# Distance attention: ScalarE copies the normed rows of the last batch row after the copies of the turned rows

**Profiler page.** The page is one execution under the profiler, slowest core; times in us unless marked ns, Lnnn a source line. Parts: engine busy times, 40 slices in busy tenths (PEclk is TensorE's granted clock), DMA queues, the critical chain, the costliest instruction groups (busy, mean ns, idle before and its releaser), DMA issues. The chain is left out here.

```text
span 4094.5 us, 85796 instructions
## 1 busy us (share of the span) xinstructions
PE 3559.4 (87%) x26342; PEld 3165.0 (77%) x26342; DVE 2741.4 (67%) x6596; ACT 2287.8 (56%) x5806; POOL 1241.3 (30%) x1873
## 2 busy tenths in 40 slices
PE   0299999999999978999999997899576298999989
PEld 0288889888888876777777775899454198999989
DVE  8677777777777775666666665666465644666566
ACT  0288888888888864555555554666344033444433
POOL 1144444444444330222222222222453171000044
PEclk9999999999999988999999998999788599999999
DMA  3633333333333320000000000555110021333333
GB/s 97 149 91 90 90 90 90 86 93 88 91 89 89 86 73 1 7 10 12 12 6 12 12 11 13 195 191 181 44 40 18 21 60 47 112 119 119 95 109 92
DMA packets 195192, 299.67 MB, mean 73 GB/s; under 512 B 29060, under 2 KB 130469, under 8 KB 194099
## 3 DMA queue, kind: packets, MB, share of 16 engines
q0 software_dynamic: 76800, 168.33, 15.7%
q1 hardware_dynamic: 116434, 129.99, 10.3%
q10 hardware_dynamic: 1888, 0.54, 0.1%
HBM read 123.45 MB, written 94.63 MB: 53 GB/s over the span
## 5 line engine op out<-in xcount | busy, mean ns | idle before, releaser
L633 ACT ACTIVATE lat_prob<-lring,lat_neg_max 96x96 f32<-96x96 f32 (+2 forms) x795 | 276.0, 414 | 391.5 <-DVE lat_neg_max L666 391.5
L492 POOL TENSOR_SCALAR attn_prob<-attn_prob,attn_inv_sum 96x288 f32<-96x288 f32 x259 | 259.4, 1002 | 734.6 <-DVE attn_inv_sum L511 734.5
L461 ACT ACTIVATE attn_prob<-ring,attn_neg_max 96x288 f32<-96x288 f32 x777 | 375.0, 488 | 117.9 <-DVE attn_neg_max L505 116.2
L666 DVE TENSOR_REDUCE lat_neg_max<-lring 96x1 f32<-96x96 f32 (+2 forms) x795 | 235.3, 347 | 152.1 <-PE lring L589 150.2
L505 DVE TENSOR_REDUCE attn_neg_max<-ring 96x1 f32<-96x288 f32 x777 | 305.9, 445 | 9.1 <-PE ring L419 2.5
L606 PE MATMUL lat_p_o<-lat_prob_t,lv 96*32 96x288 f32 (+2 forms) x1578 | 306.5, 331 | 0.0
L925 POOL DMA_DIRECT2D k_t<-k_of_pair x524 | 274.6, 531 | 77.4 <-DVE k_of_pair L1108 43.8
L419 PE MATMUL ring<-k_t,q_t 128*96 128x288 f32 x1554 | 273.3, 310 | 5.0 <-DVE q_t L1108 2.2
L1967 ACT ACTIVATE ex_act<-ex_p_g 128x384 f32<-128x384 f32 (+1 forms) x256 | 123.5, 482 | 274.4 <-PE ex_p_u L126 191.2
L588 PE MATMUL lring<-lk_t,lq_t 128*96 128x96 f32 (+2 forms) x1590 | 265.4, 292 | 7.3 <-DVE arr_logits L1663 4.1
L115 ACT ACTIVATE attn_prob_t<-attn_p_t 96x864 fp32r<-96x864 f32 x257 | 228.3, 888 | 72.5 <-PE attn_p_t L432 70.0
(11 more groups left out here) (472 smaller groups left out, 11458.9 us busy)
## 6 DMA issues: line engine op xcount, KB each, us to landing
k_t<-k_of_pair POOLq DMA_DIRECT2D x524, 144.0 KB, 3.0
xs<-zero_rows SPq DMA_DIRECT2D x64, 640.0 KB, 3.3
ex_raw<-in_L_ffn_ew POOLq DMA_DIRECT2D x48, 512.0 KB, 4.1
ex_x<-xs SPq DMA_DIRECT2D x32, 384.0 KB, 5.7
ys<-ex_y SPq DMA_DIRECT2D x32, 384.0 KB, 2.6
ex_x<-xs SPq DMA_DIRECT2D x32, 360.0 KB, 5.4
ys<-ex_y SPq DMA_DIRECT2D x32, 360.0 KB, 4.5
sh_x<-rows SPq DMA_DIRECT2D x32, 288.0 KB, 3.5
```

What stands on the lines that cost most here:

```text
L461: act.activation(self.prob[:, hd % 2, j], self.scores(hd, j), ACT.Exp, bias=self.neg_max[:, hd % 2, j:j + 1], accum_out=self.row_sum[:, hd ...
L492: pool.tensor_scalar(p, p, self.inv_sum[:, hd % 2, 2:3], None, ALU.mult).then_inc(self.scaled2.sem, 1)
L633: act.activation(self.prob[:, hd % 2, self.row[j]:self.row[j] + TR * (j + 1)], self.place(hd, j), ACT.Exp, bias=self.neg_max[:, hd % 2, j: ...
```

**Timings so far.**

| what | value |
| --- | --- |
| time, median of 3 runs | 4098.86 us (4090.39 to 4113.7) |
| time of the profiled execution | 4096.12 us |
| span of its trace | 4094.5 us |
| TensorE (PE) busy | 3559.4 us, 87% |
| VectorE (DVE) busy | 2741.4 us, 67% |
| ScalarE (ACT) busy | 2287.8 us, 56% |
| GpSimd (POOL) busy | 1241.3 us, 30% |
| first and last copy of `xc` into `rows` start at | 2940.6 and 3155.0 us |

**Reference program.**

```python
def _layernorm(x, axis=-1, eps=1e-05): ...

def _L1_attn_ref(x, U):                       # x: 16 x 288 x 256, U: 256 x 32
    y = jnp.einsum('btd,dr->btr', x, U)
    n = jnp.sum(y * y, axis=-1)
    cross = jnp.einsum('btr,bjr->btj', y, y)
    dist_sq = n[:, :, None] + n[:, None, :] - 2.0 * cross
    attn = jax.nn.softmax(-dist_sq, axis=-1)
    return jnp.einsum('btj,bjd->btd', attn, x)
...
h = h + _L0_ffn_ref(_layernorm(h, axis=-1), ...)   # the mixture of experts ahead of it
h = h + _L1_attn_ref(_layernorm(h, axis=-1), L1_attn_U)
h = h + _L1_ffn_ref(_layernorm(h, axis=-1), ...)   # routed by the logits that this stage makes
```

**Patch.** ScalarE's lap does `project(b + 1)` first and `keep_c(b - 1)` after it. Nothing else is changed: the operations, their tiles, their semaphores and the order on the other engines stay.

```diff
             def lap(b):
+                if has(b, 1):
+                    project(b + 1)
                 if later(b):
                     keep_c(b - 1)
                 if has(b, 1):
-                    project(b + 1)
                     if has(b, 2):
                         keep_x(b + 2)
                     act.wait_ge(inv_done.sem, at_batch(b)(inv_done, 1))
```

**After the run.** Change in run time: -0.26%.

The changed kernel took 4091.2 us (median of 22 runs, 4085.22 to 4113.15), and the kernel before, run beside it, 4104.79 us (median of 22). The ratio is 0.9974, with a 95% interval of 0.9962 to 0.9987: faster by 5 to 16 us.

A forecast was written before the change was run, and what follows sets the result against it. Two loops share the distance stage's lap of about 15 us: ScalarE's wait for normed rows, and the gather loop. About 5 us from six laps plus about 3 us after the last gather, off 4098.86, gave 4091 us, range 4080 to 4103.

The forecast's parts named there:

- ScalarE's wait for the normed rows: Distance stage, head of ScalarE's lap: 51.0 us over 12 laps; the turned rows' copies, some 3.2 us late, would lose this delay.
- a second loop right below the first: Distance stage: add, inverse deviation and gather into one buffer would take most of the gain; VectorE already waits 3.8 us.
- The floor of the lap: Distance stage, gather loop: a lap can't fall below about 14.95 us, which the change doesn't touch.
- The gain of the twelve laps: Distance stage: every second lap loses some 0.84 us, the others nearly nothing; about six such laps, 5 us.
- The tail: Distance stage after the last gather: one lap still has the full delay and can lose about 3 us.
- The moved copy: ScalarE, ahead of the exponentials: the 0.84 us copy of normed rows about fits the wait for maxima, 12.3 us over 12 laps.
- the way to a slower kernel: Distance stage: the copy delays the exponentials by 0.84 us in 14 laps, the projection gains nothing; about 4111 us.
- The sum: Whole kernel: the gains of the laps and the last lap together, some 8 us of 4098.86, or 0.2%.

**Why the prediction was right, and where its terms missed.**

The time fell inside the range. The change took ScalarE's wait for the normed rows away (51.0 to 5.3 us over 12 laps), but the stage became only 5.6 us shorter. The main cause is the one that was forecast, a second loop right below the first: VectorE adds the gathered rows of the experts, GpSimd takes the inverse deviation and issues six gathers into the one buffer, and VectorE waits until they have landed. That takes 14.9 us a lap whatever the order of ScalarE's copies. VectorE's wait for the gathered rows rose from 3.8 to 53.7 us over the same laps.

Four kernels show it, by the time of twelve laps (from VectorE's add for batch row 3 to that for row 15). With the gather as it is, the new order took 179.5 us and the old one 182.9 us, 3.4 us apart. With the gather issued in two halves, so that it starts earlier, the new order took 148.8 us (4061.0 us for the whole kernel) and the old one 176.2 us (4096.9 us), 27.4 us apart.

- The floor of the lap, forecast at about 14.95 us from laps that ended in a wait for the gather. Right: eleven of twelve laps took 14.8 to 15.0 us after the change. It is a chain of 4.45 us from VectorE's add to the inverse deviation, 1.43 us of inverse, 7.14 us for six issues and 1.89 us of landing. With nine gathers in place of six the lap was 18.58 us, longer by 3.7 us, the time of three issues. The Trainium skill, in the section "DMA Instruction — SWDGE (GPSIMD)" of the page "Perfetto Trace Analysis", says that the end of such an instruction in the profile is the end of writing descriptors and not of the move; the trace agrees, with the rows usable 1.89 us after the last issue's end.
- The gain of the twelve laps, forecast at six long laps that lose 0.84 us each, 5 us. Too large: 3.4 us. Three laps read from the trace were taken for a pattern of every second lap, but only four of the twelve before were long (15.8 to 15.95 us), and the changed kernel had one lap of 15.82 us whose gather landed late (the add came 2.80 us after the last issue's end, not 1.89), which gave 0.9 us back. Nor did the prediction say why laps were long. The windows of laps in the two kernels show what goes with it (length, busy time and count by engine, PEclk, the granted share of TensorE's full clock):

```profile
core 0: us, PE busy (x) PEld busy (x) DVE busy (x) ACT busy (x) POOL busy (x), PEclk, DMA share, GB/s
...
3072.45:3087.40 14.95, 11.69 (x69) 8.50 (x66) 9.88 (x31) 7.24 (x21) 8.17 (x12) 0.89 0.14 39
3087.40:3103.20 15.80, 12.22 (x59) 8.53 (x59) 9.94 (x31) 7.13 (x20) 7.64 (x9) 0.78 0.14 38
3103.20:3118.20 15.00, 11.74 (x69) 8.62 (x68) 9.91 (x32) 7.29 (x21) 8.22 (x12) 0.89 0.15 39
```

```profile
core 0: us, PE busy (x) PEld busy (x) DVE busy (x) ACT busy (x) POOL busy (x), PEclk, DMA share, GB/s
...
3080.40:3095.30 14.90, 11.58 (x61) 8.59 (x60) 9.59 (x32) 7.24 (x20) 7.88 (x10) 0.84 0.14 40
3095.30:3110.20 14.90, 12.89 (x61) 9.89 (x60) 9.57 (x32) 7.24 (x20) 7.88 (x10) 0.73 0.14 40
```

  Before (the first three), all four long laps were granted 0.78 or 0.79 of TensorE's clock, and laps at 0.89 were short enough for the gather to end them. A low clock alone does not make a long lap: two others, at 0.73 and 0.77, took 15.03 and 14.87 us. The one at 0.77 came behind a lap at 1.00 that ended in the longest wait for the gather, 1.46 us, so slack at its start is a likely reason, which no run shows. After (the last two), a lap takes 14.9 us at 0.84 and at 0.73 alike: the granted clock no longer sets it.
- The tail, from the last add of gathered rows to the last copy of `xc`, forecast at one lap that has the full delay to lose, about 3 us. It gained 2.2 us (36.8 to 34.6), and 2.7 us in one execution of a kernel with the new order in the last three laps alone. Counted from that add, the projection came 5.8 us earlier (1.07 us behind it against 6.84; the add itself came 0.9 us late there), but TensorE then sat idle for 3.74 us and worked at about half its clock, as TensorE's timeline and a window show for the kernel after, and the window for the kernel before:

```profile
3135.83 1.41 PE L2565 MATMUL dp_t<-ident,dprob 96*96 96x96 f32 x9 [3.74 <-ACT dprob L2486]
```

```profile
3135.80:3142.00 6.20, 6.17 (x31) 5.29 (x32) 1.62 (x8) 1.69 (x6) 1.03 (x2) 0.52 0.00 0
```

```profile
3133.20:3138.00 4.80, 4.57 (x38) 3.95 (x39) 2.12 (x9) 3.11 (x9) 1.04 (x2) 1.00 0.00 0
```

  The turns of the probabilities took 1.41 us after and 0.92 us before, at a granted clock of 0.52 (close to the lower level, 1.2 GHz) against 1.00. The Trainium skill, in the section "Loop structure matters more than you think" of the page "TensorE: Matmul & The Clock Gate", says that a long wait for a DMA between matmuls lets TensorE go cold, so that the next matmul runs cold. Here the wait was for ScalarE's exponentials and not for a DMA; the trace agrees so far, with 0.52 behind the idle 3.74 us. By the next projection the lead was down to 2.25 us (18.00 us behind the add against 20.25).
- The moved copy, forecast to fit ahead of the exponentials, with a delay of 0.84 us in 14 laps as the way to a slower kernel. It fits: ScalarE's wait for the maxima fell from 12.3 to 2.1 us over 12 laps, and the laps did not grow.
- The sum, forecast at 8 us. The stage of the two traces gives 5.6 us, and the ratio of 0.9974 stands for 10.7 us with an interval of 5 to 16 us. The two agree at the low end of that interval. Whether the 5 us between them are spread or gain is open: the parts of the program outside this stage differ in the two profiled executions by more than that, 11.2 us ahead of it, with the same instructions. That the median of 4091.2 us meets the 4091 us forecast is luck in good part: the forecast took its 8 us from a median of three runs, 4098.86 us, where 22 runs gave 4104.79 us.

**What to carry to other kernels.**

Before a wait is taken away, look for a second loop that already ends some of the laps: a small wait (3.8 us in 7 of 12 laps) can stand for a floor right below the present lap, and then the removal is worth the distance to that floor and not the wait. Where the floor is a gather into one buffer behind other work of the issuing engine, issuing it in halves as each half of the buffer comes free lowered it here, with the new order, from 14.9 to about 12.0 us with the same work. Neither edit alone was worth much (3.4 us for the order, 6.7 us for the halves, over twelve laps), and both together 34.1 us (182.9 to 148.8).

**What was not expected of the hardware.**

TensorE's granted clock changes from lap to lap in a loop whose laps hold the same work. In the old order with the gather issued in two halves, where VectorE waited 30.0 us between 2960 and 3110 us for TensorE's weighed rows, the length of a lap went with it in all laps behind the first: 13.49 us at 1.00, 14.60 us at 0.88 and 15.98 us at 0.79. In both kernels with halved gathers, some laps ran at the full clock and others at about three quarters, with the same work in each.
